# Three decoder sublayers in float32: products of split operands against plain float32 products in column tiles

## The chip, the cores and the metric

One core of a Trainium2 chip. The metric is the device time of one execution in microseconds (us), lower is better.

## The reference

32 sequences of 128 tokens, 256 features, 16 heads of 16. Three sublayers, each with a residual and a layer norm behind it:

```python
x = _layernorm(x + _L0_attn_ref(x, ...))          # causal self-attention
x = _layernorm(x + _L0_xattn_ref(x, ctx, ...))    # keys and values from ctx, a mask
x = _layernorm(x + _L0_ffn_ref(x, ...))           # attention + mixture of experts
# attention: q, k, v = x @ W + b; softmax(q k^T / 4) v; the first two then @ W_out + b_out
# experts:   gate = softmax(x @ W_gate + b_gate); the best 2 of 8
#            sum over the 8 of combine * (x @ W_experts[e] + b_experts[e])
```

Everything is float32.

## The kernel before, in words

The work is cut into items of two sequences (256 tokens): 16 items in each of three layers (the sublayers above), 48 in all. x stays in SBUF (`X`). Every step of an item has a kind and a planned time: `TIMES` gives the time of each kind relative to the item's start, `PERIOD` the distance of two items, `SHIFTS` corrections for single items. `ORDER` (line 158) sorts all steps by that time, and each engine walks through `ORDER` and does the steps that are its own, in that order, with waits on semaphores. So the order on an engine is fixed when the program is built, and steps of about three neighbouring items are interleaved.

The steps of an item: the transposed input ("in" loads it in layers 0 and 1; in layer 1 q comes from x and k and v from ctx; "xt" transposes x on TensorE in layers 1 and 2), the projections "q", "k", "v", the split of q and k in three bfloat16 parts (ScalarE and GpSimd), DMAs that stack the parts ("qs", "ks", on SP), "s1" with "max" (scores on TensorE, row maxima on VectorE), "maxt" (their transpose, into the stacks), "s2" with "exp" (the scores again, with the maximum taken off, then exponentials), "pv" (probabilities by values), "zT", "z", "zt" (transposes and the division), "out" (output projection, layers 0 and 1), and in layer 2 "gateT", "bias" (the combine weights transposed, and their product with the experts' biases) and eight "expert" steps with "combine" on VectorE.

The operands of the projections, the experts and the biases are split: ScalarE rounds a float32 tile to float32r (`x_high`, `c_high`, `z_high`, `piece_high`), VectorE subtracts that from the original (`x_low`, `c_low`, `z_low`, `piece_low`), and `three_pass` (line 512) sums high x high, high x low and low x high in PSUM:

```python
def three_pass(dst, lhs_h, lhs_l, rhs_h, rhs_l):
    for c in range(C):
        for k, (a, b) in enumerate(((lhs_h, rhs_h), (lhs_h, rhs_l), (lhs_l, rhs_h))):
            mm = pe.matmul(dst, a(c), b(c), start=(c == 0 and k == 0), stop=(c == C - 1 and k == 2))
```

C is 2, since the 256 input features are two chunks of 128 rows of the array. Each instruction has 128 stationary columns. A q, k or out step, and a v step of layers 0 and 1, is 12 such instructions with 256 moving columns; a v step of layer 2 (there are two an item) is 6 with 264; an expert step is 6 with 512. "pv" (`values`, line 643 on) already works otherwise: 16 products of plain float32, each with 32 stationary columns and 128 moving ones, dealt out over the array's four column tiles by `tile_position=(0, o)`. A plain float32 product is shown as two MATMUL instructions by the profile; one of the two is called a pass below. The first six products (line 521) only warm the engine up: plain float32, 32 stationary and 512 moving columns. Lines that matter below: 515 (`three_pass`), 531 (`output_bias`, plain float32 over the whole array), 659 ("pv"), 612 and 615 ("s1"), 636 and 639 ("s2"), 668, 677 and 540 (float32 transposes), 623 ("maxt", 32 stationary columns), 695 ("gateT"), 702 ("bias").

Of the kernel before, what the change touches and what calls it, by code (L numbers as in the profile page):

```python
# [7 lines left out]
F32 = mybir.dt.float32  # L8
F32R = mybir.dt.float32r
# [8 lines left out]
E = 8  # L18
# [24 lines left out]
BIAS_ROWS = 3 * E + 2  # L43
# [72 lines left out]
PIECE_TIMES = [(20.0, 50.0, 52.0), (54.0, 82.0, 84.0), (90.0, 114.0, 116.0), (120.0, 146.0, 148.0),  # L116
               (150.0, 178.0, 180.0), (182.0, 210.0, 212.0), (270.0, 300.0, 302.0), (304.0, 332.0, 334.0)]
# [35 lines left out]
def turn(n):  # L153
# [5 lines left out]
                for kind, times in TIMES[layer(n)].items() for part, t in enumerate(times)]  # L159
               + [(t, kind, j, 0) for j, times in enumerate(PIECE_TIMES)  # L160
                  for kind, t in zip(("wload", "whi", "wlo"), times)]
# [12 lines left out]
for _kind in TURN:  # L174
# [5 lines left out]
READER = {("xt", 0): ("xl", 0), ("q", 0): ("qe", 0), ("k", 0): ("ke", 0), ("v", 0): ("ve", 0), ("v", 1): ("ve", 1),  # L180
          ("maxt", 0): ("mt", 0), ("pv", 0): ("za", 0), ("pv", 1): ("za", 1), ("zT", 0): ("z", 0),
          ("zT", 1): ("z", 1), ("zt", 0): ("zl", 0), ("out", 0): ("sum", 0), ("gateT", 0): ("cbt", 0),
# [49 lines left out]
SPLIT_SLOTS = 3  # L232


def split_slot(name, n):
    l, p = divmod(n, NSTEP)
    if l == 1:
        return 2 if name == "x" else (p + 1) % 2
    return (p if l == 0 else 2 - p) % SPLIT_SLOTS


def last_reader(name, n):

    pieces = {0: [("q", 0), ("k", 0), ("v", 0)], 1: [("q", 0)] if name == "x" else [("k", 0), ("v", 0)],
              2: [("q", 0), ("k", 0), ("v", 1), ("expert", E - 1)]}[layer(n)]
    kind, part = max(pieces, key=lambda piece: WHEN[(piece[0], n, piece[1])])
    return kind, n, part


SPLIT_BEFORE = {}  # L250
_last = {}
for _, _kind, _n, _ in ORDER:
    if _kind in ("xh", "ch"):
        _use = (_kind[0], _n)
        SPLIT_BEFORE[_use] = _last.get(split_slot(*_use))
        assert SPLIT_BEFORE[_use] is None or WHEN[last_reader(*SPLIT_BEFORE[_use])] < WHEN[(_kind, _n, 0)], _use
        _last[split_slot(*_use)] = _use
# [5 lines left out]
def decoder(nc, t, out):  # L263
    with ExitStack() as stack:
# [6 lines left out]
        def bufs(name, n, shape, dt=F32):  # L271
# [3 lines left out]
        IN = bufs("in_t", 2, [P, C, TOK])  # L275
        SH = bufs("split_hi", SPLIT_SLOTS, [P, C, TOK], F32R)
        SL = bufs("split_lo", SPLIT_SLOTS, [P, C, TOK], F32R)
        ZH = sb("z_hi", [P, C, TOK], F32R)
        ZL = sb("z_lo", [P, C, TOK], F32R)
# [26 lines left out]
        CB = bufs("combine", 2, [P, PB, QUAD])  # L306
        CBH = sb("combine_hi", [P, PB, E], F32R)
        CBT = sb("combine_t", [QUAD, TOK], F32R)
        WH0, WL0 = sb("w_hi0", [P, C, 4 * D], F32R), sb("w_lo0", [P, C, 4 * D], F32R)
        WH1, WL1 = sb("w_hi1", [P, C, 4 * D], F32R), sb("w_lo1", [P, C, 4 * D], F32R)  # L310
        WH2, WL2 = sb("w_hi2", [P, C, 2 * D + VG], F32R), sb("w_lo2", [P, C, 2 * D + VG], F32R)
        WHE, WLE = sb("w_hi_experts", [P, C, 4 * D], F32R), sb("w_lo_experts", [P, C, 4 * D], F32R)
        WH, WL = [WH0, WH1, WH2], [WL0, WL1, WL2]
        STAGE = sb("stage", [P, C, 2 * D])
        IDB = sb("ident_b", [P, P], BF16)
        CONST = sb("consts", [P, 2 * P + E + 1])
        IDF = CONST[:, 0:P]
        IOTA = CONST[:, 2 * P:2 * P + E]
        LOW_ROWS = CONST[0:BIAS_ROWS, 2 * P + E:2 * P + E + 1]
# [5 lines left out]
        EB = sb("expert_bias", [BIAS_ROWS, D])  # L325
        EBH = sb("expert_bias_hi", [BIAS_ROWS, D], F32R)
        EBP = sb("expert_bias_parts", [BIAS_ROWS, D], F32R)
# [15 lines left out]
        first_hi, first_lo = sem("first_hi"), sem("first_lo")  # L343
        w_loaded, w_hi_done, w_lo_done = sem("w_loaded"), sem("w_hi_done"), sem("w_lo_done")
        in_loaded = [sem(f"in_loaded{j}") for j in range(2)]
# [4 lines left out]

        xt_psum, xh_done, xl_done, ch_done, cl_done = (
            sem(name) for name in ("xt_psum", "xh_done", "xl_done", "ch_done", "cl_done"))
        psum = {x: sem(f"{x}_psum") for x in "qk"}
        full_done, hi_done, rest_done, mid_done, low_done = (
# [44 lines left out]
        def bank(kind, n, part=0):  # L401
            return WB[BANK[(kind, n, part)]]

        def split_free(eng, name, n):

            use = SPLIT_BEFORE[(name, n)]
            if use is None:
# [317 lines left out]
        def _(act):  # L725
# [15 lines left out]
            def x_high(n, part):  # L741
                l = layer(n)
                if n == 0:
                    return
# [472 lines left out]
```

## Time and profile before

| | |
|---|---|
| median of 3 runs | 916.25 us (915.74 to 918.46) |
| span of the profiled execution, first to last instruction | 915.5 us |
| own time of the profiled execution | the page gives none beside its span |
| granted TensorE clock, mean | 0.994 of 2.4 GHz |
| busy: PE / weight loads / DVE / ACT / POOL | 96% / 81% / 84% / 64% / 47% |
| layer 0, layer 1, layer 2 run, roughly | 15 to 285, 285 to 540, 540 to 915 us |

PE is TensorE's matmul side, DVE VectorE, ACT ScalarE, POOL GpSimd, SP the engine that issues the DMAs. A matmul's shown duration contains some latency that the next one overlaps, so the distance from one start to the next is what it costs; a "busy" PE can be waiting a little.

### The profile page before, as it was taken

To read this page: it belongs to the slowest core of one execution; us is meant where nothing else is said; L and a number is where in the kernel's file an instruction comes from. 1 tells how busy PE (TensorE), PEld (TensorE's weight loads), DVE (VectorE), ACT (ScalarE), POOL (GpSimd) and SP (SyncE) were. 2 spreads that over 40 slices of the span, in tenths; PEclk is the share of its full clock that TensorE was granted. 3 is DMA by queue.
4 is the path that set the end of the run, shared out by engine and by line. 5 is a ranking of instruction groups with operands and counts; after the bars stand their busy time and mean duration, and the time that the engine had idled before them with its cause. 6 is when DMAs were issued, how large, how long until landed. Compare 5 with 4: busy or idle time off the path is not lost.

```text
span 915.5 us, 28485 instructions
## 1 busy us (share of the span) xinstructions
PE 875.7 (96%) x10018; PEld 745.9 (81%) x10018; DVE 767.5 (84%) x3508; ACT 587.5 (64%) x1211; POOL 427.0 (47%) x588
## 2 busy tenths in 40 slices
PE   7899899999999999999999999999999999999996
PEld 4688788888878888888888788888888888888874
DVE  2689787999888988888887888888888888888985
ACT  5578787888867878778787654444555544555533
POOL 7678787898774545445453322222222222222201
PEclk9999999999999999999999999999999999999999
DMA  5665565655544544444343322222222232322200
GB/s 177 171 167 164 142 177 147 165 152 152 150 114 119 149 114 117 129 115 125 107 126 92 80 54 72 83 82 83 83 83 83 82 83 83 83 81 74 78 28 25
DMA packets 98163, 100.47 MB, mean 110 GB/s; under 512 B 10701, under 2 KB 90599, under 8 KB 98023
## 3 DMA queue, kind: packets, MB, share of 16 engines
q1 hardware_dynamic: 98023, 98.66, 38.9%
q8 instruction: 81, 1.33, 0.6%
q14 instruction: 59, 0.48, 0.2%
HBM read 18.14 MB, written 4.19 MB: 24 GB/s over the span
## 4 chain that ended last, share of the span: by engine, by line
PE 73%; issue 7%; DMA 7%; ACT 5%; DVE 4%; SPq 1%; POOL 1%; ACTq 0%; POOLq 0%; DVEq 0%
PE work L515 38%; PE work L659 9%; PE scores L636 8%; PE max_scores L612 7%; DMA q_stack<-neg_max_t 5%; PE work L668 3%; PE scores L639 3%; ACT attn L819 2%; DMA q_stack<-q_parts 1%; PE work L540 1%; DVE max_scores L985 1%; SPq L442 1%; PE work L521 1%; ACT neg_max_t L813 1%; PE work L677 1%
## 5 line engine op out<-in xcount | busy, mean ns | idle before, releaser
L985 DVE CUSTOM_DVE_ANT_0 max_scores<-max_scores,mask_qk 128x128 f32<-128x128 f32 x872 | 223.3, 324 | 37.2 <-PE max_scores L612 37.1
L819 ACT ACTIVATE attn<-scores 128x512 f32<-128x512 f32 x384 | 215.8, 596 | 55.8 <-PE scores L636 49.2
L612 PE MATMUL max_scores<-k_stack,q_stack 126*128 126x128 bf16 x1536 | 145.8, 221 | 6.8 <-DMA q_stack<-q_parts 3.7
L636 PE MATMUL scores<-q_stack,k_stack 128*128 128x128 bf16 x1536 | 141.2, 220 | 11.2 <-DMA q_stack<-neg_max_t 7.7
L612 PEld LDWEIGHTS max_scores<-k_stack,q_stack 126*128 126x128 bf16 x1536 | 98.9, 98 | 40.2 <-issue 19.5
L1099 POOL TENSOR_TENSOR q_full<-q_full,q_parts 128x512 f32<-128x512 f32 x48 | 56.3, 1174 | 152.8 <-ACT q_parts L777 152.8
L1058 DVE SCALAR_TENSOR_TENSOR x_all<-work,combine,x_all 128x256 f32<-128x256 f32 x256 | 121.3, 479 | 6.6 <-PE work L515 1.9
L988 DVE TENSOR_REDUCE neg_max<-max_scores 128x4 f32<-128x512 f32 x166 | 112.3, 680 | 12.8 <-PE max_scores L615 9.9
L985 DVE DVE_READ_ACCUMULATOR2_ANT neg_max<- 128x1 f32 x872 | 122.9, 141 | 0.0
L636 PEld LDWEIGHTS scores<-q_stack,k_stack 128*128 128x128 bf16 x1536 | 96.7, 97 | 30.8 <-DMA q_stack<-neg_max_t 13.8
L515 PE MATMUL work<-split_hi,w_hi 128*128 128x256 f32 x384 | 115.7, 301 | 3.0 <-DVE split_lo L888 2.8
L515 PE MATMUL work<-w_hi,split_hi 128*128 128x256 f32 (+2 forms) x320 | 112.7, 352 | 0.0
L515 PE MATMUL work<-split_hi,w_lo 128*128 128x256 f32 x384 | 108.4, 282 | 0.0
L515 PE MATMUL work<-split_lo,w_hi 128*128 128x256 f32 x384 | 108.3, 282 | 0.0
L659 PE MATMUL work<-attn,v_ones 128*32 128x128 f32 x3072 | 103.8, 275 | 2.4 <-issue 1.4
L515 PE MATMUL work<-w_hi,split_lo 128*128 128x256 f32 (+2 forms) x320 | 104.4, 326 | 0.0
L515 PE MATMUL work<-w_lo,split_hi 128*128 128x256 f32 (+2 forms) x320 | 104.4, 326 | 0.0
L1141 POOL TENSOR_TENSOR var_eps<-mean_var,epsilon 128x2 f32<-128x2 f32 x48 | 13.2, 276 | 190.2 <-DVE mean_var L1025 190.2
L659 PEld LDWEIGHTS work<-attn,v_ones 128*32 128x32 f32 x3072 | 78.8, 110 | 22.6 <-issue 18.6
L1155 POOL TENSOR_SCALAR_AFFINE_SELECT attn<-attn 128x512 f32<-128x512 f32 x128 | 84.9, 684 | 19.8 <-ACT attn L819 19.4
L825 ACT ACTIVATE attn<-work 128x512 f32<-128x512 f32 x96 | 57.0, 594 | 54.7 <-PE work L659 54.4
L1106 POOL TENSOR_TENSOR q_parts<-q_full,q_parts 128x512 bf16<-128x512 f32 x48 | 55.7, 1160 | 63.2 <-ACT q_parts L783 63.2
(125 smaller groups left out, 2098.9 us busy)
## 6 DMA issues: line engine op xcount, KB each, us to landing
k_stack<-k_parts SPq DMA_DIRECT2D x288, 128.0 KB, 2.6
q_stack<-q_parts SPq DMA_DIRECT2D x288, 128.0 KB, 2.5
in_t<-in_xt SPq DMA_DIRECT2D x16, 256.0 KB, 3.1
x_all<-in_x SPq DMA_DIRECT2D x16, 256.0 KB, 3.0
in_t<-in_ct SPq DMA_DIRECT2D x16, 256.0 KB, 3.4
out<-x_all SPq DMA_DIRECT2D x16, 256.0 KB, 2.2
stage<-in_e SPq DMA_DIRECT2D x4, 512.0 KB, 5.1
stage<-in_qk SPq DMA_DIRECT2D x2, 512.0 KB, 4.3
```

Source lines behind the costliest of these rows:

```text
L515: mm = pe.matmul(dst, a(c), b(c), start=(c == 0 and k == 0), stop=(c == C - 1 and k == 2))
L612: mm = pe.matmul(dst[:, b, h2, :], head(QS, n, 2 * p + h2, b, ROWS), head(KS, n, 2 * p + h2, b, ROWS), start=(b + h2 == 0), stop=(b + h2 = ...
L636: mm = pe.matmul(dst[:, b, h2, :], head(KS, n, 2 * p + h2, b, rows), head(QS, n, 2 * p + h2, b, rows), start=(b + h2 == 0), stop=(b + h2 = ...
L659: mm = pe.matmul(dst[o:o + QUAD, p * P:(p + 1) * P], VA[n % VALUES][:, b, h * VH:h * VH + QUAD], attn("exp", n, 4 * f + p)[:, 2 * b + h2, ...
L819: act.activation(attn("exp", n, p)[:, :, :], SS[g % 2][:, :, :, :].rearrange("k b h q -> k (b h) q"), ACT.Exp).then_inc(probs_done, 1)
L825: act.activation(attn("za", n, f)[:, :, :].rearrange("p k q -> p (k q)"), bank("pv", n, f)[:, :], ACT.Copy).then_inc(za_done[f], 1)
L985: ins = dve.tensor_tensor_reduce(scores, scores, MQ[l][:, :], -1.0, HUGE, ALU.add, ALU.min, NM[n % 2][:, b, h:h + 1])
L988: ins = dve.tensor_reduce(NM[n % 2][:, :, 2 * p:2 * p + 2], SM[g % 2][:, :, :, :], AX.X, ALU.max, negate=True)
L1058: ins = dve.scalar_tensor_tensor(out=x, in0=src[:, half * D:(half + 1) * D], scalar=CB[n % 2][:, b, e:e + 1], in1=x, op0=ALU.mult, op1=ALU ...
L1099: pool.tensor_tensor(FULL[x][:, :, :], FULL[x][:, :, :], PART[x][:, 0, :, :], ALU.subtract).then_inc(rest_done[x], 1)
L1106: pool.tensor_tensor(PART[x][:, 2, :, :], FULL[x][:, :, :], PART[x][:, 1, :, :], ALU.subtract).then_inc(low_done[x], 1)
L1155: pool.affine_select(probs, probs, [[0, 2 * PB], [1, P]], ALU.is_ge, 0.0, base=0, channel_multiplier=-1).then_inc(causal_done, 1)
```

## The change

`three_pass` becomes `product`: plain float32 operands, and each product cut in four of 32 stationary columns, one for each column tile.

```diff
-            def three_pass(dst, lhs_h, lhs_l, rhs_h, rhs_l):
+            def product(dst, lhs, rhs):
+
                 for c in range(C):
-                    for k, (a, b) in enumerate(((lhs_h, rhs_h), (lhs_h, rhs_l), (lhs_l, rhs_h))):
-                        mm = pe.matmul(dst, a(c), b(c), start=(c == 0 and k == 0), stop=(c == C - 1 and k == 2))
+                    for o in range(0, P, QUAD):
+                        mm = pe.matmul(dst[o:o + QUAD, :], lhs(c)[:, o:o + QUAD], rhs(c), start=(c == 0), stop=(c == C - 1),
+                                       tile_position=(0, o), skip_group_check=True)
                 return mm
...
                 for b in range(PB):
-                    mm = pe.matmul(dst[:, b * D:(b + 1) * D], CBT[0:BIAS_ROWS, b * P:(b + 1) * P], EBP[:, :],
-                                   start=True, stop=True)
+                    for o in range(0, P, QUAD):
+                        mm = pe.matmul(dst[o:o + QUAD, b * D:(b + 1) * D], CBT[:, b * P + o:b * P + o + QUAD], EB[:, :],
+                                       start=True, stop=True, tile_position=(0, o))
                 mm.then_inc(eb_psum, 1)
```

The splits go: on ScalarE `piece_high`, `c_high` and the layer-0 part of `x_high`; on VectorE `first_low`, `x_low`, `c_low`, `z_low`, `piece_low`, two of the four operations that end the combine weights. ScalarE's copies out of PSUM stay ("xh" in layers 1 and 2, "zh"), now into plain float32. Weights are loaded straight to their place, each piece with a semaphore of its own and without a wait; the inputs into a ring of six buffers (`XT`, before two loading buffers and three pairs of split ones), where a load waits for the last product that reads its buffer:

```diff
-                m = n - 2
-                sp.wait_ge(xl_done if m < NSTEP else cl_done, turn(m))
-                sp.dma_start(IN[n % 2][:, :, :], t["xt" if n < NSTEP else "ct"][n % NSTEP]).then_inc(in_loaded[n % 2], 16)
+                if n >= 4:
+                    sp.wait_ge(in_loaded[n % 4], 16 * (n // 4))
+                ring_free(sp, "in", n)
+                sp.dma_start(XT[RING_SLOT[("in", n)]][:, :, :], t["xt" if n < NSTEP else "ct"][n % NSTEP]).then_inc(in_loaded[n % 4], 16)
...
-PIECE_TIMES = [(20.0, 50.0, 52.0), (54.0, 82.0, 84.0), (90.0, 114.0, 116.0), (120.0, 146.0, 148.0),
-               (150.0, 178.0, 180.0), (182.0, 210.0, 212.0), (270.0, 300.0, 302.0), (304.0, 332.0, 334.0)]
+PIECE_TIMES = [20.0, 26.0, 90.0, 96.0, 150.0, 156.0, 270.0, 276.0]
```

The kinds that are left keep their planned times, except the weight loads (above) and the input loads ("in") of layer 0, which go from -76.28 to -62.0. On PE, DVE, ACT and POOL the order of the steps that are left is what it was. Two places on PE show it; x8 and x16 count products, each of which the profile will show as two passes.

PE in layer 2, between the transposed gates of an item and the next expert product. Before (the product's other three instructions follow and repeat the three):

```order
L695 MATMUL work<-consts,combine 32x128 x2
L659 MATMUL work<-attn,v_ones 32x128 x16
L702 MATMUL work<-expert_bias_parts,combine_t 128x256 x2
L636 MATMUL scores<-q_stack,k_stack 128x128 x8
L612 MATMUL max_scores<-k_stack,q_stack 128x128 x4
L668 MATMUL work<-consts,attn 128x128 x4
L515 MATMUL work<-w_hi,split_hi 128x512
L515 MATMUL work<-w_lo,split_hi 128x512
L515 MATMUL work<-w_hi,split_lo 128x512
```

With the change:

```order
L679 MATMUL work<-consts,combine 128x128 x2
L644 MATMUL work<-attn,v_ones 32x128 x16
L687 MATMUL work<-expert_bias,combine_t 32x256 x8
L621 MATMUL scores<-q_stack,k_stack 128x128 x8
L597 MATMUL max_scores<-k_stack,q_stack 128x128 x4
L653 MATMUL work<-consts,attn 128x128 x4
L500 MATMUL work<-w_experts,x_t 32x512 x8
```

The order of the steps is the same; the expert step is 8 products of 32 stationary columns in place of 6 of 128, and the bias step 8 in place of 2.

PE in layer 1, around an output projection (stationary z, moving weights). Before (nine more of line 515 follow):

```order
L612 MATMUL max_scores<-k_stack,q_stack 128x128 x4
L515 MATMUL work<-w_hi,z_hi 128x256
L515 MATMUL work<-w_lo,z_hi 128x256
L515 MATMUL work<-w_hi,z_lo 128x256
L515 MATMUL work<-w_hi,z_hi 128x256
```

With the change:

```order
L597 MATMUL max_scores<-k_stack,q_stack 128x128 x4
L500 MATMUL work<-w,z_t 32x256 x16
L621 MATMUL scores<-q_stack,k_stack 128x128 x4
L624 MATMUL scores<-mask_kq,ident_b 128x512
L597 MATMUL max_scores<-k_stack,q_stack 128x128 x4
```

Here a step in column tiles now stands between steps that use the whole array.

## Rows read from the trace of the kernel before

**Rows 1.** The page: busy time of each engine, and the granted clock in 40 slices.
```profile
PE 875.7 (96%) x10018; PEld 745.9 (81%) x10018; DVE 767.5 (84%) x3508; ACT 587.5 (64%) x1211; POOL 427.0 (47%) x588
PEclk9999999999999999999999999999999999999999
```
**Rows 2.** The page: the chain that ended last, shares of the span.
```profile
PE 73%; issue 7%; DMA 7%; ACT 5%; DVE 4%; SPq 1%; POOL 1%; ACTq 0%; POOLq 0%; DVEq 0%
```
**Rows 3.** Stretches of layers 0, 1 and 2: length, then busy us (instructions) by engine.
```profile
40.00:270.00 230.00, 216.23 (x2956) 193.36 (x2953) 198.66 (x1055) 185.34 (x373) 189.81 (x271) 1.00 0.55 153
290.00:510.00 220.00, 217.12 (x2774) 187.27 (x2773) 186.19 (x1137) 170.98 (x345) 104.07 (x139) 1.00 0.44 118
570.00:820.00 250.00, 248.21 (x2410) 208.34 (x2410) 222.89 (x728) 126.43 (x278) 64.07 (x84) 1.00 0.29 81
```
**Rows 4.** The same stretches, line 515 alone: busy PE (instructions), busy weight loads.
```profile
570.00:820.00 250.00, 179.26 (x878) 135.09 (x878) 1.00 0.29 81
290.00:510.00 220.00, 93.51 (x672) 82.77 (x670) 1.00 0.44 118
40.00:270.00 230.00, 99.10 (x720) 88.15 (x720) 1.00 0.55 153
```
**Rows 5.** Timeline of PE in layer 2: start us, us, what (xcount).
```profile
700.85 0.40 PE L515 MATMUL work<-w_hi_experts,split_lo 128*128 128x512 f32 x1
701.17 1.08 PE L659 MATMUL work<-attn,v_ones 128*32 128x128 f32 x32
702.07 0.27 PE L623 MATMUL work<-ident_b,neg_max_parts 128*32 128x128 bf16 x2
702.28 0.50 PE L515 MATMUL work<-w_hi_experts,split_hi 128*128 128x512 f32 x1
...
703.30 0.39 PE L515 MATMUL work<-w_lo_experts,split_hi 128*128 128x512 f32 x1
703.53 0.40 PE L515 MATMUL work<-w_hi_experts,split_lo 128*128 128x512 f32 x1
703.76 0.60 PE L668 MATMUL work<-consts,attn 128*128 128x128 f32 x4
```
**Rows 6.** Timeline of PE: output projection in layer 1, v step and projection in layer 2.
```profile
407.38 0.36 PE L515 MATMUL work<-w_hi,z_hi 128*128 128x256 f32 x1
...
408.88 0.40 PE L636 MATMUL scores<-q_stack,k_stack 128*128 128x128 bf16 x4
...
707.64 0.37 PE L515 MATMUL work<-w_hi,split_hi 128*128 128x264 f32 x1
...
708.45 0.40 PE L515 MATMUL work<-w_hi_experts,split_hi 128*128 128x512 f32 x1
...
712.22 0.28 PE L515 MATMUL work<-split_hi,w_hi 128*128 128x256 f32 x1
...
713.64 0.40 PE L515 MATMUL work<-w_hi,split_hi 128*128 128x512 f32 x1
```
**Rows 7.** Timeline of PE: plain float32 passes before this change, warm-up and output bias.
```profile
7.77 2.31 PE L521 MATMUL work<-v_ones 128*32 128x512 f32 x5
...
154.67 0.59 PE L531 MATMUL work<-w_lo,col_bias 128*128 128x256 f32 x2
155.10 0.60 PE L531 MATMUL work<-w_hi,col_bias 128*128 128x256 f32 x2
155.53 0.60 PE L531 MATMUL work<-w_lo,col_bias 128*128 128x256 f32 x2
```
**Rows 8.** Timeline of PE in layer 2: "pv", "bias", and what follows.
```profile
719.09 1.08 PE L659 MATMUL work<-attn,v_ones 128*32 128x128 f32 x32 [0.16 <-issue]
720.10 0.50 PE L702 MATMUL work<-expert_bias_parts,combine_t 26*128 26x256 f32 x2
720.53 0.62 PE L636 MATMUL scores<-q_stack,k_stack 128*128 128x128 bf16 x8
```
**Rows 9.** Groups on DVE that go: busy us, mean ns, idle before and its releaser.
```profile
L1015 DVE TENSOR_TENSOR z_lo<-work,z_hi 128x512 fp32r<-128x512 f32 x32 | 22.1, 690 | 5.7 <-ACT z_hi L846 5.5
L891 DVE TENSOR_TENSOR split_lo<-work,split_hi 128x512 fp32r<-128x512 f32 x32 | 21.9, 686 | 3.3 <-ACT split_hi L752 3.2
L888 DVE TENSOR_TENSOR split_lo<-in_t,split_hi 128x512 fp32r<-128x512 f32 x16 | 18.4, 1152 | 2.8 <-ACT split_hi L749 2.8
L933 DVE TENSOR_TENSOR split_lo<-in_t,split_hi 128x512 fp32r<-128x512 f32 x16 | 12.2, 761 | 0.3 <-ACT split_hi L757 0.2
```

More of the change, by code:

```diff
@@ L40 @@
 VG = D + E
-BIAS_ROWS = 3 * E + 2
+BIAS_ROWS = E + 1
 VH = DH + 1
@@ L159 @@
                 for kind, times in TIMES[layer(n)].items() for part, t in enumerate(times)]
-               + [(t, kind, j, 0) for j, times in enumerate(PIECE_TIMES)
-                  for kind, t in zip(("wload", "whi", "wlo"), times)]
+               + [(t, "wload", j, 0) for j, t in enumerate(PIECE_TIMES)]
                + [(t, kind, l, 0) for l, times in enumerate(BIAS_TIMES) for kind, t in zip(("bo", "bor"), times)])
@@ L175 @@
     assert list(TURN[_kind]) == sorted(TURN[_kind]), _kind
-READER = {("xt", 0): ("xl", 0), ("q", 0): ("qe", 0), ("k", 0): ("ke", 0), ("v", 0): ("ve", 0), ("v", 1): ("ve", 1),
+READER = {("xt", 0): ("xh", 0), ("q", 0): ("qe", 0), ("k", 0): ("ke", 0), ("v", 0): ("ve", 0), ("v", 1): ("ve", 1),
           ("maxt", 0): ("mt", 0), ("pv", 0): ("za", 0), ("pv", 1): ("za", 1), ("zT", 0): ("z", 0),
-          ("zT", 1): ("z", 1), ("zt", 0): ("zl", 0), ("out", 0): ("sum", 0), ("gateT", 0): ("cbt", 0),
+          ("zT", 1): ("z", 1), ("zt", 0): ("zh", 0), ("out", 0): ("sum", 0), ("gateT", 0): ("cbt", 0),
           ("bias", 0): ("eb", 0)}
@@ L247, in last_reader, with assign_ring @@
     return kind, n, part
[L250 to L257, printed above, removed]
+def assign_ring():
+    slot, before = {}, {}
+    free_at, last = [-1e9] * RING, [None] * RING
+    for t, kind, n, _ in ORDER:
+        if kind not in ("in", "xh"):
+            continue
+        j = min(range(RING), key=lambda i: free_at[i])
+        assert free_at[j] <= t, (kind, n, t, free_at)
+        slot[(kind, n)], before[(kind, n)] = j, last[j]
+        reader_kind, m, part = last_reader(n, kind)
+        free_at[j], last[j] = WHEN[(reader_kind, m, part)] + 0.01, (kind, n)
+    return slot, before
+RING_SLOT, RING_BEFORE = assign_ring()
 STACKS = 3
@@ L342, in decoder @@
         first_loaded = [sem(f"first_loaded{j}") for j in range(2)]
-        first_hi, first_lo = sem("first_hi"), sem("first_lo")
-        w_loaded, w_hi_done, w_lo_done = sem("w_loaded"), sem("w_hi_done"), sem("w_lo_done")
-        in_loaded = [sem(f"in_loaded{j}") for j in range(2)]
+        w_loaded = [sem(f"loaded_{piece}") for piece in PIECES]
+        in_loaded = [sem(f"in_loaded{j}") for j in range(4)]
         x_loaded = [sem(f"x_loaded{j}") for j in range(4)]
@@ L402, in bank, with ring_free @@
             return WB[BANK[(kind, n, part)]]
-        def split_free(eng, name, n):
-            use = SPLIT_BEFORE[(name, n)]
+        def ring_free(eng, kind, n):
+            use = RING_BEFORE[(kind, n)]
             if use is None:
                 return
-            kind, m, part = last_reader(*use)
-            done = {"expert": e_psum, "q": psum["q"], "k": psum["k"], "v": v_psum[part % PB]}[kind]
-            eng.wait_ge(done, count(kind, m, part) if kind == "expert" else turn(m) if kind == "v" and part else m + 1)
+            before, m = use
+            rkind, m, part = last_reader(m, before)
+            done = {"expert": e_psum, "q": psum["q"], "k": psum["k"], "v": v_psum[part % PB]}[rkind]
+            eng.wait_ge(done, count(rkind, m, part) if rkind == "expert" else turn(m) if rkind == "v" and part else m + 1)
         def pair(n):
@@ L502, in _ @@
             sp.wait_ge(bias_loaded, 16)
+            for j in range(4):
+                sp.wait_ge(in_loaded[j], 16 * 2 * NSTEP // 4)
         @block.tensor
@@ L524, in output_bias @@
                 if l == 0:
-                    pe.wait_ge(first_lo, 2)
-                else:
-                    pe.wait_ge(w_lo_done, PIECES.index("vo1") + 1)
-                dst = mine("bo", l)
-                for c in range(C):
-                    for k, w in enumerate((WH[l], WL[l])):
-                        mm = pe.matmul(dst[:, 0:D], COLB[:, l, 2, c:c + 1].to_broadcast([P, P]),
-                                       w[:, c, 3 * D:4 * D].bitcast(F32), start=(c + k == 0), stop=(c + k == C))
+                    pe.wait_ge(first_loaded[1], 16)
+                    pe.wait_ge(bias_loaded, 16)
+                else:
+                    loaded("vo1")
+                mm = product(mine("bo", l)[:, 0:D], lambda c: COLB[:, l, 2, c:c + 1].to_broadcast([P, P]),
+                             lambda c: W[l][:, c, 3 * D:4 * D])
                 mm.then_inc(bo_psum, 1)
@@ L544, in source @@
             def source(n):
-                s = split_slot("c" if layer(n) == 1 else "x", n)
-                return SH[s], SL[s]
+                return XT[RING_SLOT[("in" if layer(n) < 2 else "xh", n)]]
             def source_ready(n):
-                if layer(n) == 1:
-                    pe.wait_ge(cl_done, turn(n))
-                else:
-                    pe.wait_ge(xl_done, n + 1)
-            def feature_major(x, n, hi, lo):
+                if layer(n) < 2:
+                    pe.wait_ge(in_loaded[n % 4], 16 * (n // 4 + 1))
+                else:
+                    pe.wait_ge(xh_done, n - NSTEP + 1)
@@ L567, in feature_major @@
                 mm.then_inc(psum[x], 1)
             def q(n, part):
-                pe.wait_ge(xl_done, n + 1)
-                s = split_slot("x", n)
-                feature_major("q", n, SH[s], SL[s])
+                if layer(n) == 1:
+                    pe.wait_ge(xh_done, n - NSTEP + 1)
+                    feature_major("q", n, XT[RING_SLOT[("xh", n)]])
+                else:
+                    source_ready(n)
+                    feature_major("q", n, source(n))
             def k(n, part):
@@ L708, in expert @@
                 if turn(n) == 1 and b == 0:
-                    pe.wait_ge(w_lo_done, PIECES.index(f"e{g}") + 1)
-                (hi, lo), (wh, wl, o, width) = source(n), piece_to[f"e{g}"]
+                    loaded(f"e{g}")
+                src = source(n)
                 source_ready(n)
-                mm = three_pass(mine("expert", n, u)[:, :],
-                                lambda c: hi[:, c, b * P:(b + 1) * P], lambda c: lo[:, c, b * P:(b + 1) * P],
-                                lambda c: wh[:, c, o:o + width], lambda c: wl[:, c, o:o + width])
+                mm = product(mine("expert", n, u)[:, :], lambda c: src[:, c, b * P:(b + 1) * P], lambda c: WE[g][:, c, :])
                 mm.then_inc(e_psum, 1)
@@ L845, in z_high @@
                 act.wait_ge(zt_psum, n + 1)
-                act.activation(ZH[:, :, :].rearrange("p c t -> p (c t)"), bank("zt", n)[:, :], ACT.Copy).then_inc(zh_done, 1)
-            work = {"va": v_copy, "whi": piece_high, "xh": x_high, "ch": c_high, "qe": q_full, "ke": k_full, "qh": q_high, "kh": k_high,
+                act.activation(ZT[:, :, :].rearrange("p c t -> p (c t)"), bank("zt", n)[:, :], ACT.Copy).then_inc(zh_done, 1)
+            work = {"va": v_copy, "xh": x_high, "qe": q_full, "ke": k_full, "qh": q_high, "kh": k_high,
                     "qm": q_middle, "km": k_middle, "gexp": gate_exps, "mt": max_t, "exp": probs, "za": z_aug, "zh": z_high, "norm": normalise}
@@ L1076, in moe_statistics @@
                 statistics(n)
-            work = {"bor": bias_sum, "wlo": piece_low, "xl": x_low_later, "cl": c_low, "ve": v, "gtop": gate_top, "max": row_max,
-                    "nm": max_parts, "z": z_tokens, "zl": z_low, "sum": out_sum, "cbt": gate_t,
+            work = {"bor": bias_sum, "ve": v, "gtop": gate_top, "max": row_max,
+                    "nm": max_parts, "z": z_tokens, "sum": out_sum, "cbt": gate_t,
                     "eb": expert_bias, "combine": combine, "zadd": z_add, "stat": moe_statistics}
@@ L1187 @@
     consts = np.concatenate([np.eye(P), np.tril(np.ones((P, P))),
-                             np.tile(np.arange(E), (P, 1)), (np.arange(P)[:, None] // E == 1) | (np.arange(P)[:, None] == 3 * E + 1)], axis=1).astype(np.float32)
+                             np.tile(np.arange(E), (P, 1))], axis=1).astype(np.float32)
     row = np.concatenate([a(L0_attn_b_proj), a(L0_xattn_bo), a(L0_ffn_b_gate)])
@@ L1205 @@
         "vg2": weight(w2[:, 2 * D:], a(L0_ffn_W_gate)),
-        "eb": np.concatenate([a(L0_ffn_b_experts)] * 3 + [a(L0_ffn_b_qkv)[None, 2 * D:]] * 2), "rows": rows, "cols": cols, "consts": consts,
+        "eb": np.concatenate([a(L0_ffn_b_experts), a(L0_ffn_b_qkv)[None, 2 * D:], np.zeros((P - BIAS_ROWS, D), np.float32)]), "rows": rows, "cols": cols, "consts": consts,
     }
```

192 lines of the change are left out of this document (49 added, 143 removed), and 25 rows, old and new, of tables (SHIFTS, TIMES).

## The prediction

> **What bounds the kernel now.** I read the page's busy times first. PE is busy for 96% of the span, at a granted clock of nine tenths or more of 2.4 GHz in every slice, DVE for 84% [rows 1]. The reader should see that only PE has no room as an average. The chain of what ended last is PE for 73% [rows 2]. The stretches say where: in layer 2 PE is busy 248.2 of 250 us, in layer 1 217.1 of 220, in layer 0 216.2 of 230 [rows 3]. Line 515 alone, the products that change, is 179 of the 250 us of layer 2 and some 43% of the other two [rows 4]. An item has 48 instructions of that line in layers 0 and 1 and 84 in layer 2, so the counts in [rows 4] make 15, 14 and 10.45 items: an item takes 15.3, 15.7 and 23.9 us. PE's visible idle time is 0.9, 0.2 and 0.2 us of these.
>
> So the question is what a product costs on PE. Work that goes from other engines gives back only what PE waits for them.
>
> **What a product costs, old and new.** Old: an expert step starts at 702.28, the next step at 703.76, 1.48 us for six instructions that are 0.23 us apart; directly behind another product, without the start, it is 6 x 0.23 = 1.40 [rows 5]. A q or k step in layer 2 takes 713.64 - 712.22 = 1.42 us, an output projection in layer 1 1.50, a v step of 264 columns 0.81 [rows 6].
>
> New: plain float32. Two rows show it without the new form. The output bias does two passes of 256 columns in 155.53 - 155.10 = 0.43 us, 0.215 a pass over the whole array [rows 7]. It shows 0.60 us for the pair, so a shown duration holds 0.17 us more than the spacing. The warm-up, with 32 stationary columns like the new products, shows five passes of 512 columns in 2.31 us; less 0.17 that is 0.43 a pass [rows 7]. So a pass of plain float32 takes 0.84 ns a column, two clocks at 2.4 GHz, with 32 stationary columns as with 128, and a product takes two passes: four clocks a column, where the three split products took three and a little.
>
> Do the four tiles run side by side? "pv" has 32 passes of 128 columns in 702.07 - 701.17 = 0.90 us [rows 5]: 0.113 for each round of four. One pass of 128 columns alone would be half of 0.215, 0.108. So four tiles cost what one does, and nothing less. Tiling by itself takes nothing off the stream, since 128 stationary columns at once would cost the same 0.215.
>
> - Projection (q, k, out, v of layers 0 and 1): 16 products, 32 passes, 8 rounds x 0.215 = 1.72 us, against 1.42 to 1.50.
> - v step of layer 2: 4 rounds x 0.222 = 0.89 against 0.81.
> - Expert step: 4 rounds x 0.43 = 1.72 against 1.48, or 1.40 for the three of eight that stand right behind another product.
> - Bias step: 720.53 - 720.10 = 0.43 now [rows 8]; 8 products, 4 rounds x 0.215 = 0.86.
>
> The Trainium skill (TensorE: Matmul & The Clock Gate, Part 3, the measured speedups of packing) gives 2.38 times for three column tiles, not 3. By that the rounds would be a quarter longer, and the sum some 130 us more; the row of "pv" speaks against it.
>
> **Going in and out of the tiles.** The last expert instruction starts at 700.85 and "pv" at 701.17: 0.32, where 0.23 is the spacing; entering costs 0.09 us. "pv" followed by a step of 32 stationary columns takes 0.90 [rows 5], followed by one over the whole array 1.01 [rows 8]: leaving costs 0.11. So each stretch of tiled steps pays 0.20. In the order an item of layer 2 has two such stretches before and seven now, one of layer 1 three and five, one of layer 0 two and five (the whole program 114 and 272).
>
> **Sum by item.** Layer 2: experts 5 x 0.24 + 3 x 0.32 = 2.2, q and k 2 x 0.30 = 0.6, v 2 x 0.08 = 0.2, bias 0.4, five stretches 1.0: 4.3 us with rounding, x 16 = 69 us. PE has no idle time there to take it. Layer 1: 4 x 0.22 = 0.9, two stretches 0.4: 1.3. Layer 0: 0.9 and three stretches: 1.5. Here some of it fills waits. The visible idle is 0.9 us an item in layer 0 and 0.2 in layer 1, and DVE loses a 1.15 and a 0.69 us subtraction an item in layer 0, 0.76, 0.69 and 0.69 in layer 1 [rows 9], which were in front of the projections on an engine busy for 13.2 and 13.3 us an item [rows 3]. I let half of the idle be filled in layer 0 and most of it in layer 1: +1.0 and +1.1 an item, 16 and 18 us.
>
> Costed at nothing: the dropped DVE and ACT work itself (it ran beside PE; DVE falls to 11.4, 11.2 and 20.6 us an item, far under PE); ACT's copies stay; the loads and the ring, since transfers are a share of 0.55 or less of the DMA engines [rows 3] and a ring load waits only for products planned long before, but behind such a wait stand the stacks of q and k on SP, and if it is late PE's scores are next; the start, since the warm-up fills PE to 7.77 + 2.31 = 10.08 us either way; and the transposed gates, 128 stationary columns for 32 (the stream is the same 128 columns). Bounds for these together, which no row gives: from -5 to +15 us.
>
> Sum: 69 + 18 + 16 = +103 on the span of 915.5 gives 1018.5; the median of the runs is 0.75 above the span, so **1019 us**.
>
> Low end: layer 0's 0.9 us fits in its idle time, layer 1 pays 0.7, layer 2 its 3.3 without stretches: 11 + 53 = +64, **980**. High end: all is paid, 24 + 21 + 69, each of the 12 tiled steps of a layer 2 item loses another 0.03 us to the skew of its tiles (6), and late transfers 15: +135, **1052**.
>
> **Rivals.**
> *Faster: "pv" is bound by issue, not by its stream.* 0.90 us for 32 passes is 28 ns a pass. If that is the price of issuing a weight load and a matmul, and the tiles would stream faster, then passes of 256 columns might cost little more. At 0.028 a pass a projection is 0.90 us, an expert step 0.45, and DVE becomes the bound in layer 2 at 20.6 us an item: 3.3 x 16 = 53 us saved, and in layers 0 and 1 some 4 x 0.6 less the stretches, 1.4 to 2, 45 us: about **820 us**. It decides from the point where a round of 512 columns is under (1.45 - 0.1) / 4 = 0.34 us and one of 256 under 0.16. For it: issue and stream give the same figure at 128 columns, so "pv" can't tell. Against: the warm-up passes have 32 stationary columns and take 0.43 us, with nothing to issue in between [rows 7]. What remains is that a single tile might be slower than four. The Trainium skill has this rule too (the same page, on the 56 ns gap): starts are never closer than about 25 ns. Here it would turn the sign of my forecast. 8%.
> *The slack takes more.* PE fills waits that the modelled ends hide, and the freed DVE shortens the others, in layers 0 and 1 down to nothing: 915.5 + 50 = 966. 5%.
> *New waits.* The order keeps times planned for shorter products, so PE arrives later at what SP, ACT and DVE expect, or a ring load holds up the stacks: 1 to 2 us an item in one layer, 1055 to 1080. Against: PE is the last in nearly all chains, and the others only get more room. 6%.
> *The tiles don't overlap fully* where all four stream the same columns, which "pv" doesn't do: at a quarter more per round 0.43 us on 288 long steps and 0.22 on 32 v steps, 1150; with two at a time over 1400. 3%.
>
> **Chances.** A measurement of this kernel can tell about 0.3%, 3 us. The forecast (PE pays for four clocks a column and the changes of tiling) has 78% and gives 980 to 1052. The rest is above. Faster 0.08; within 0.3% 0.01, between the cases; slower 0.91. The range of 980 to 1052 leaves out about 2 in 10.
>
> **What would show it.** Per round: about 0.215 us at 256 columns and 0.43 at 512 in the timeline, an isolated projection near 1.9 us from start to start with entry and exit, an expert step the same. Item distances of 16.3, 16.8 and 28.2 us. PE busy 97% or more and DVE near 67% of a longer span. It is wrong if 32 passes of 256 columns take about 0.9 us or well over 1.8, if layer 2's items come closer than 26 us apart, or if PE has new idle time in front of scores, released by DMAs of the stacks.

## The result, and the profile after

The changed kernel takes 1027.35 us (1027.08 to 1027.88, 4 runs) where the kernel before took 916.0 (4 runs): a ratio of 1.120, 95% interval 1.118 to 1.122. The forecast was 1019 us in a range of 980 to 1052. The profiled execution has a span of 1025.6 us.

The page of the changed kernel, busy time by engine, granted clock, and the chain by engine and by line:

```profile
PE 998.5 (97%) x15058; PEld 588.2 (57%) x15058; DVE 712.0 (69%) x3351; ACT 570.8 (56%) x1169; POOL 414.3 (40%) x588
PEclk9999999999999999999999999999999999999999
PE 89%; issue 6%; ACT 2%; POOL 1%; DMA 1%; DVE 1%; SPq 1%; ACTq 0%; POOLq 0%; DVEq 0%
PE work L500 50%; PE max_scores L597 9%; PE work L644 8%; PE scores L621 8%; PE work L653 4%; PE scores L624 3%; PE work L526 2%; PE work L662 1%; PE work L687 1%; ACT attn L777 1%; PE work L509 1%; SPq L425 1%; PE max_scores L600 1%; DMA q_stack<-neg_max_t 0%; PE work L608 0%
```

Against [rows 1, 2] PE has gained 123 us of busy time and 16 points of the chain, DVE has lost 55 us and is now idle for almost a third of the span. The stretches of the three layers (length, then busy PE, weight loads, DVE, ACT, POOL, the clock, the DMA share, GB/s):

```profile
40.00:285.00 245.00, 237.13 (x4068) 161.72 (x4069) 170.90 (x999) 172.62 (x344) 178.75 (x267) 1.00 0.52 144
325.00:560.00 235.00, 234.78 (x3864) 160.39 (x3861) 164.66 (x1100) 164.22 (x333) 98.19 (x135) 1.00 0.40 106
650.00:930.00 280.00, 280.00 (x3768) 137.75 (x3771) 211.23 (x631) 116.37 (x252) 57.63 (x79) 1.00 0.24 67
```

In layer 0 PE was busy for 94% and is for 97%; layer 1 went from 99% [rows 3] to 99.9%, and this stretch of layer 2 has no idle time left. The waits that grew most are on the other side: ScalarE's exponentials now wait 94.6 us for the scores (49.2 before), and VectorE's row maxima 87.6 (37.1 before).

What a product costs now is read from PE's timeline. Layer 2, with two transposes of the gates (line 679) that are one item apart:

```profile
822.14 0.39 PE L679 MATMUL work<-consts,combine 128*128 128x128 f32 x2
822.46 1.08 PE L644 MATMUL work<-attn,v_ones 128*32 128x128 f32 x32
823.35 1.05 PE L687 MATMUL work<-expert_bias,combine_t 128*32 128x256 f32 x16
824.33 0.62 PE L621 MATMUL scores<-q_stack,k_stack 128*128 128x128 bf16 x8
...
840.99 0.39 PE L621 MATMUL scores<-q_stack,k_stack 128*128 128x128 bf16 x4
841.31 1.92 PE L500 MATMUL work<-w_experts,x_t 128*32 128x512 f32 x16
843.05 1.91 PE L500 MATMUL work<-x_t,w 128*32 128x256 f32 x32
844.77 1.90 PE L500 MATMUL work<-w_experts,x_t 128*32 128x512 f32 x16
846.49 1.91 PE L500 MATMUL work<-x_t,w 128*32 128x256 f32 x32
848.22 1.90 PE L500 MATMUL work<-w_experts,x_t 128*32 128x512 f32 x16
850.05 0.62 PE L597 MATMUL max_scores<-k_stack,q_stack 126*128 126x128 bf16 x8
850.51 0.39 PE L621 MATMUL scores<-q_stack,k_stack 128*128 128x128 bf16 x4
850.73 0.39 PE L679 MATMUL work<-consts,combine 128*128 128x128 f32 x2
```

Between two tiled steps a projection takes 844.77 - 843.05 = 1.72 us and an expert step 1.72, exactly eight and four rounds of the working; the first of a stretch takes 1.74, and in it the four tiles start 7 ns apart, one after another. Entering is 0.32 - 0.23 = 0.09 us (840.99 to 841.31, for four score matmuls that take 0.23), and the last step before scores takes 1.83 in place of 1.72: 0.11 to leave. The bias step is 0.98, 0.87 and 0.11. An item of layer 2 takes 850.73 - 822.14 = 28.59 us; 28.2 was forecast. In the middle of layer 1 the distance is 17.1 us (forecast 16.8), in layer 0 16.1, or 16.4 on average (16.3).

Where the 110 us of span came in, by the last statistics of each layer on DVE. Before:

```profile
286.24 0.18 DVE L1025 BATCH_NORM_AGGREGATE mean_var<-bn_stats 128x2 f32<-128x6 f32 x1
...
545.19 0.18 DVE L1025 BATCH_NORM_AGGREGATE mean_var<-bn_stats 128x2 f32<-128x6 f32 x1
...
910.03 0.18 DVE L1025 BATCH_NORM_AGGREGATE mean_var<-bn_stats 128x2 f32<-128x6 f32 x1
```

After:

```profile
307.56 0.18 DVE L931 BATCH_NORM_AGGREGATE mean_var<-bn_stats 128x2 f32<-128x6 f32 x1
...
585.30 0.18 DVE L931 BATCH_NORM_AGGREGATE mean_var<-bn_stats 128x2 f32<-128x6 f32 x1
...
1019.92 0.18 DVE L931 BATCH_NORM_AGGREGATE mean_var<-bn_stats 128x2 f32<-128x6 f32 x1
```

Layer 0 with the start is 21 us later, layer 1 adds 40.1 - 21.3 = 19, layer 2 109.9 - 40.1 = 70. The forecast had 16, 18 and 69.

### The profile page after: what moved, and what is told of

The parts are those of the page before. It is cut to its first block, busy times and chain, and to the rows that moved or that the text cites. A ratio compares the mean times of both kernels' runs of the same rounds, so it can differ in the third digit from the quotient of the medians.

```text
span 1025.6 us, 38303 instructions
## 1 busy us (share of the span) xinstructions
PE 998.5 (97%) x15058; PEld 588.2 (57%) x15058; DVE 712.0 (69%) x3351; ACT 570.8 (56%) x1169; POOL 414.3 (40%) x588
## 4 chain that ended last, share of the span: by engine, by line
PE 89%; issue 6%; ACT 2%; POOL 1%; DMA 1%; DVE 1%; SPq 1%; ACTq 0%; POOLq 0%; DVEq 0%
PE work L500 50%; PE max_scores L597 9%; PE work L644 8%; PE scores L621 8%; PE work L653 4%; PE scores L624 3%; PE work L526 2%; PE work L662 1%; PE work L687 1%; ACT attn L777 1%; PE work L509 1%; SPq L425 1%; PE max_scores L600 1%; DMA q_stack<-neg_max_t 0%; PE work L608 0%
## 5 line engine op out<-in xcount | busy, mean ns | idle before, releaser
L897 DVE CUSTOM_DVE_ANT_0 max_scores<-max_scores,mask_qk 128x128 f32<-128x128 f32 x872 | 224.0, 324 | 87.7 <-PE max_scores L597 87.6
L777 ACT ACTIVATE attn<-scores 128x512 f32<-128x512 f32 x384 | 216.1, 596 | 105.1 <-PE scores L621 94.6
L500 PE MATMUL work<-w_experts,x_t 128*32 128x512 f32 x2048 | 244.6, 596 | 0.0
L500 PE MATMUL work<-x_t,w 128*32 128x256 f32 x3072 | 185.2, 381 | 1.0 <-ACT attn L783 1.0
L500 PEld LDWEIGHTS work<-x_t,w 128*32 128x32 f32 x3072 | 94.5, 110 | 77.6 <-issue 26.3
L500 PEld LDWEIGHTS work<-w_experts,x_t 128*32 128x32 f32 x2048 | 61.9, 109 | 94.6 <-issue 84.0
L621 PEld LDWEIGHTS scores<-q_stack,k_stack 128*128 128x128 bf16 x1536 | 98.2, 97 | 30.1 <-issue 18.8
L1046 POOL TENSOR_TENSOR var_eps<-mean_var,epsilon 128x2 f32<-128x2 f32 x48 | 9.4, 197 | 227.5 <-DVE mean_var L931 227.5
L500 PE MATMUL work<-w,x_t 128*32 128x256 f32 (+1 forms) x1536 | 97.1, 384 | 0.1
L644 PEld LDWEIGHTS work<-attn,v_ones 128*32 128x32 f32 x3072 | 81.2, 110 | 23.7 <-issue 19.1
L1060 POOL TENSOR_SCALAR_AFFINE_SELECT attn<-attn 128x512 f32<-128x512 f32 x128 | 79.4, 638 | 34.6 <-ACT attn L777 34.6
L918 DVE RECIPROCAL z_recip<-work 128x8 f32<-128x8 f32 x192 | 26.6, 180 | 76.6 <-PE work L653 76.6
```

What stands on the lines that cost most here:

```text
L500: mm = pe.matmul(dst[o:o + QUAD, :], lhs(c)[:, o:o + QUAD], rhs(c), start=(c == 0), stop=(c == C - 1), tile_position=(0, o), skip_group_ch ...
L621: mm = pe.matmul(dst[:, b, h2, :], head(KS, n, 2 * p + h2, b, rows), head(QS, n, 2 * p + h2, b, rows), start=(b + h2 == 0), stop=(b + h2 = ...
L644: mm = pe.matmul(dst[o:o + QUAD, p * P:(p + 1) * P], VA[n % VALUES][:, b, h * VH:h * VH + QUAD], attn("exp", n, 4 * f + p)[:, 2 * b + h2, ...
L777: act.activation(attn("exp", n, p)[:, :, :], SS[g % 2][:, :, :, :].rearrange("k b h q -> k (b h) q"), ACT.Exp).then_inc(probs_done, 1)
L897: ins = dve.tensor_tensor_reduce(scores, scores, MQ[l][:, :], -1.0, HUGE, ALU.add, ALU.min, NM[n % 2][:, b, h:h + 1])
L1060: pool.affine_select(probs, probs, [[0, 2 * PB], [1, P]], ALU.is_ge, 0.0, base=0, channel_multiplier=-1).then_inc(causal_done, 1)
```

## The experiments

The theory is the prediction's: PE's stream of four clocks a column, plus the way in and out of the tiles, and nothing for the splits that went. The first four runs take these three apart, and e7_splits_and_bias mends the one among them that misled.

**e1_full: the tiles alone undone.** Plain float32 stays, over the whole array, the bias step too.

```diff
-                    for o in range(0, P, QUAD):
-                        mm = pe.matmul(dst[o:o + QUAD, :], lhs(c)[:, o:o + QUAD], rhs(c), start=(c == 0), stop=(c == C - 1),
-                                       tile_position=(0, o), skip_group_check=True)
+                    mm = pe.matmul(dst, lhs(c), rhs(c), start=(c == 0), stop=(c == C - 1))
```

> The changed kernel with its plain float32 products over the whole array (128 stationary columns, one product in place of four tiled ones; the bias step too). My theory (the stream of four clocks a column sets the price, and the tiles only add the way in and out): a projection stays at 8 passes of 0.216 us = 1.73 and an expert step at 1.72; 158 tiled stretches of 0.2 to 0.23 us go, and the first weight load of a step may cost 0.05: 985 to 1005 us. Rival (the tiles are what makes plain float32 pay, by running side by side faster than the whole array): slower than 1027. Rival (the number of instructions costs, 15058 matmuls against 10018): well under 980.

Measured: 998.99 us (998.51 to 1000.04, 4 runs), 1.087 of the kernel before (1.082 to 1.092). Its timeline in layer 2:

```profile
708.81 1.94 PE L499 MATMUL work<-w_experts,x_t 128*128 128x512 f32 x4
710.59 1.89 PE L499 MATMUL work<-x_t,w 128*128 128x256 f32 x8
712.31 1.88 PE L499 MATMUL work<-w_experts,x_t 128*128 128x512 f32 x4
714.03 1.89 PE L499 MATMUL work<-x_t,w 128*128 128x256 f32 x8
```

A step takes 1.72 us again, now with 8 or 4 passes in place of 32 or 16. Both rivals are out. The stream is the same with and without tiles, and the number of instructions adds nothing to the length of a step (9082 matmuls here, 15058 in the changed kernel). The tiles are worth 1027.35 - 998.99 = 28 us, all of it loss: over the 158 stretches that they add, 0.18 us each. That is a little under the 0.20. A likely part of the difference is that the whole array pays 0.06 at the start of a stretch (1.78 for the first step above, 1.72 for the next), where its first weights are loaded; no run tests this. The larger part of the change's cost, 999 - 918 = 81 us, is plain float32 itself, less what the dropped splits give back (e7_splits_and_bias, below).

**e2_tiles_outer: the order within a product.**

```diff
-                for c in range(C):
-                    for o in range(0, P, QUAD):
+                for o in range(0, P, QUAD):
+                    for c in range(C):
```

> The changed kernel with the two loops of the product swapped, so that both chunks of one column tile are issued before the next tile's. Theory: the engine overlaps four tiles only when neighbouring instructions are of different tiles; with four passes of one tile in a row a projection would take up to 32 x 0.216 / 1.3 us, so far above 1100 us in all. Rival (each tile has its own queue and goes on by itself): within 1% of 1027.

Measured: 1036.2 us in one run (before 917.68), 0.9% above the changed kernel. My theory missed and the rival's range holds. In its timeline the steps in the middle of a stretch keep their length:

```profile
706.71 1.96 PE L500 MATMUL work<-x_t,w 128*32 128x256 f32 x32
708.44 1.97 PE L500 MATMUL work<-w_experts,x_t 128*32 128x512 f32 x16
710.15 1.98 PE L500 MATMUL work<-x_t,w 128*32 128x256 f32 x32
711.88 1.97 PE L500 MATMUL work<-w_experts,x_t 128*32 128x512 f32 x16
713.78 0.62 PE L597 MATMUL max_scores<-k_stack,q_stack 126*128 126x128 bf16 x8
```

1.73, 1.71, 1.73 us: a tile that has work goes on beside the others even when its instructions don't alternate with theirs. Only the end is longer, 1.90 for the last step against 1.83. The four starts of a round of 512 columns lie 31 ns apart here, 7 ns in the changed kernel; that the tiles begin and end later one behind the other would explain the 9 us, and one run doesn't fix its size.

**e3_switch_only: the way in and out of the tiles alone.** The split products stay as they were; a tiny matmul of 32 stationary columns stands in front of each step from the fourth item on. It names no tile position, nor does "maxt", which has 32 stationary columns as well. There are 308 of these; 34 of them stand behind a step with 32 stationary columns, so some 275 stretches are added.

```diff
+                if n > 2 and kind in ("q", "k", "v", "out", "expert"):
+                    pe.matmul(bank(kind, n, part)[0:QUAD, 0:QUAD], IDB[:, 0:QUAD], IDB[:, 0:QUAD], start=True, stop=True,
+                              skip_group_check=True)
```

> The kernel before, its split products untouched, with one extra bfloat16 matmul of 32 stationary and 32 moving columns in front of each q, k, v, out and expert step from the fourth item on; it writes a corner of the bank that the step then overwrites. That adds about 275 stretches in a column tile and hardly any stream. Theory: each costs 0.2 to 0.25 us on PE, 55 to 69 us, of which layers 0 and 1 may hide some: 955 to 985 us. Rival (changing the tiling is free, and the 0.09 and 0.11 us around the values step are something else of that step): under 925 us.

Measured: 982.77 us (981.87 to 983.12, 4 runs), 1.070 of the kernel before (1.065 to 1.075), in the expected range. Its timeline, a projection and an expert step side by side in layer 2:

```profile
701.34 0.28 PE L518 MATMUL work<-split_lo,w_hi 128*128 128x256 f32 x1
701.46 0.28 PE L518 MATMUL work<-split_hi,w_lo 128*128 128x256 f32 x1
701.66 0.19 PE L511 MATMUL work<-ident_b 128*32 128x32 bf16 x1
701.78 0.51 PE L518 MATMUL work<-w_hi,split_hi 128*128 128x512 f32 x1
702.13 0.39 PE L518 MATMUL work<-w_lo,split_hi 128*128 128x512 f32 x1
702.36 0.39 PE L518 MATMUL work<-w_hi,split_lo 128*128 128x512 f32 x1
```

A matmul of 32 moving columns, which would stream in some 0.01 us (an estimate from 0.22 for 512 columns of bfloat16), puts 0.20 between the last product and itself where 0.12 is the spacing, and 0.12 behind itself; and the next weights come late (0.35 to the second pass, 0.23 after that). The 65 us over 275 added stretches are 0.24 us each, the late weights included. So a stretch has a price of its own, which needs no stream: the 0.2 us stands around the values step, the new steps and this dummy.

**e4_splits_kept and e7_splits_and_bias: the dropped splits.** The kernel before with all its splits, but one plain float32 product of the high parts (low parts left out); e7_splits_and_bias has the bias step in plain float32 as well.

```diff
-                    for k, (a, b) in enumerate(((lhs_h, rhs_h), (lhs_h, rhs_l), (lhs_l, rhs_h))):
-                        mm = pe.matmul(dst, a(c), b(c), start=(c == 0 and k == 0), stop=(c == C - 1 and k == 2))
+                    mm = pe.matmul(dst, lhs_h(c).bitcast(F32), rhs_h(c).bitcast(F32), start=(c == 0), stop=(c == C - 1))
```

> The kernel before with all its splits on ScalarE and VectorE, but each product is one plain float32 product of the high parts over the whole array; the two products with low parts are left out. PE's stream is that of e1_full. Theory: dropping the splits is worth little, since PE is the bound: within 1% of e1_full. Rival (the removed VectorE and ScalarE work pays back a good part of what the products cost): over 2% above e1_full.

> e4_splits_kept with the bias step in plain float32 too, so that its stream on PE is that of e1_full and the splits are the only difference. In the traces an item of layers 0 and 1 takes 0.3 us longer in e4_splits_kept than in e1_full and one of layer 2 0.54 less, which the bias step explains. Theory: 16 x 0.5 = 8 us above e4_splits_kept, 1005 us, so the splits cost about 6 us. Rival (the splits cost nothing, the difference in layers 0 and 1 is made up in layer 2): 999 us.

Measured: 997.64 us (996.82 to 998.3) and 1007.91 us (1006.9 to 1008.22), 4 runs each; e1_full, with the same stream as the second, has 998.99. So the first comparison alone would have misled: it seemed to say that the splits are free, when the cheaper bias step (0.43 us for 0.97) had hidden them. With that gone they cost 9 us, 0.9%, a little more than the 6 expected. The two kernels also differ in how weights and inputs are loaded and in the transposed gates (32 or 128 stationary columns), so the 9 us hold these too. Against the kernel before, e7_splits_and_bias puts the products alone, with the bias step, at 1008 - 918 = 90 us. The stretch of layer 1 of e7_splits_and_bias, then of e1_full:

```profile
325.00:560.00 235.00, 232.81 (x2524) 186.68 (x2526) 188.72 (x1119) 168.33 (x342) 100.41 (x134) 1.00 0.39 105
```
```profile
325.00:560.00 235.00, 234.53 (x2579) 189.21 (x2577) 166.04 (x1080) 166.62 (x336) 99.94 (x138) 1.00 0.40 107
```

In the same time e1_full gets 2579 matmuls done and the other 2524. DVE spent 23 us more there, and PE stood idle for 2.2 us against 0.5; the rest of the difference is probably in waits that the modelled ends cover. From the last statistics of one layer to those of the next, the extra time is 5.0 us in layer 1 and 1.7 in layer 2; in layer 0, from its first item's to its last's, it is 1.5.

**e5_one_product and e8_two_products: less stream than before.** The kernel before with high x high alone, and with high x high and high x low. The edit below is that of the second, without the `stop` of the last product, which changes with it; what each leaves out is in its expectation.

```diff
-                    for k, (a, b) in enumerate(((lhs_h, rhs_h), (lhs_h, rhs_l), (lhs_l, rhs_h))):
+                    for k, (a, b) in enumerate(((lhs_h, rhs_h), (lhs_h, rhs_l))):
```

> The kernel before with its splits, but each product is one float32r product of the high parts (one clock a column); the two with low parts are left out. Against e4_splits_kept only the form of the pass changes, from four clocks a column to one. Theory (PE's stream is the price): PE stops being the bound, a projection falls from 1.73 to about 0.5 us and an expert step from 1.72 to 0.5, and VectorE with 13, 13 and 21 us an item binds: 800 to 850 us. Rival (waits between the engines hold the time, not the stream): above 880 us.

> The kernel before with two of its three products (high x high and high x low); low x high is left out. It stands between the kernel before and e5_one_product, where the granted clock fell to 0.85 in layer 2 and an item there took 24.8 us, more than the 23.9 of the kernel before with three times the stream. Theory: in e5_one_product PE's gaps brought the half clock, and that ate the gain; with two products PE is denser, the clock stays near full and layer 2 comes to 21.5 to 23 us an item: 850 to 885 us, faster than e5_one_product (897) with more work. Rival (waits between VectorE and PE set layer 2 whatever the clock): 895 to 910 us.

Measured: 897.15 us (896.25 to 899.07) and 897.62 us (894.82 to 899.32), 4 runs each, 0.978 and 0.977 of the kernel before. Against e4_splits_kept the one-clock pass is worth 100 us, so the pass is the price between these two. But both theories missed, and both results lie in the range of the rival, by which waits between the engines hold the time. Layer 2 of e5_one_product, then of e8_two_products:

```profile
570.00:800.00 230.00, 168.91 (x1628) 123.90 (x1628) 197.76 (x634) 109.11 (x240) 55.62 (x75) 0.85 0.28 78
```
```profile
570.00:800.00 230.00, 197.43 (x1918) 156.90 (x1921) 202.74 (x655) 112.11 (x249) 57.59 (x76) 0.93 0.29 80
```

DVE is busy for 86 and 88%, PE for 73 and 86%, and the granted clock is down to 0.85 and 0.93. Over the whole program, in e8_two_products PE waits for the combine weights, 30.1 us in 16 waits, where the kernel before had 2.2 us in two:

```profile
PE work L695 <- DVE combine L974: 30.1, 16, 3.1
```

In the stretches above nearly all of PE's waits of note are for DVE: in e5_one_product 25.9 us for additions into `x_all`, 17.5 for the combine weights and 12.5 for row maxima, in e8_two_products 18.5 for the combine weights and 10.6 for the additions. So at 24 us an item layer 2 is held by DVE's results, for which PE waits in a fixed order, and not by PE's stream alone. It even got longer: from the last statistics of layer 1 to those of layer 2 the kernel before takes 364.8 us, e5_one_product 376.0 and e8_two_products 370.6. The 20 us that the two gain come from layers 0 and 1 alone. My clock theory did not come out: with a third of the products back the clock rose and the time stayed. How much of each run the half clock costs stays open, since in both runs gaps and clock come together and none has the one without the other.

**e6_wide_max: fewer stretches.** If a stretch costs 0.2 us, the kernel before can lose some. In layer 1 the transpose of the row maxima (32 stationary columns) stands alone; padded with zeros to 128 it needs no tile. Its buffer becomes four times as wide and is cleared once at the start.

```diff
+                    wide = 4 if layer(n) == 1 else 1
+                    mm = pe.transpose(dst[0:wide * MAX_PARTS * H, b * P // 2:(b + 1) * P // 2].bitcast(BF16),
+                                      NMB[:, b, 0:wide * MAX_PARTS, :, :].rearrange("p k h c -> p (k h c)"), IDB[:, :])
```

> The kernel before; in layer 1, where the transpose of the row maxima stands alone between steps over the whole array, its stationary operand is padded with zeros from 32 to 128 columns. 16 tiled stretches go and no work on the path is added. Theory: 16 x 0.19 = 3 us less, 0.996 to 0.998 of the kernel before. Rival (a stretch that short costs nothing, or its place is taken by a wait): 0.999 to 1.001.

Measured: 916.49 us (913.93 to 918.54, 12 runs) against 917.98 (17 runs), a ratio of 0.998 (0.996 to 0.999). Its timeline, behind that of the kernel before:

```profile
418.60 0.28 PE L515 MATMUL work<-w_hi,split_lo 128*128 128x256 f32 x1
418.80 0.28 PE L623 MATMUL work<-ident_b,neg_max_parts 128*32 128x128 bf16 x2
419.02 0.66 PE L668 MATMUL work<-consts,attn 128*128 128x128 f32 x4
419.43 0.36 PE L515 MATMUL work<-split_hi,w_hi 128*128 128x256 f32 x1
```

```profile
418.75 0.28 PE L515 MATMUL work<-w_hi,split_lo 128*128 128x256 f32 x1
418.87 0.28 PE L624 MATMUL work<-ident_b,neg_max_parts 128*128 128x128 bf16 x2
418.99 0.61 PE L669 MATMUL work<-consts,attn 128*128 128x128 f32 x4
419.50 0.36 PE L515 MATMUL work<-split_hi,w_hi 128*128 128x256 f32 x1
```

The transpose comes 0.12 us after the last product in place of 0.20, and what follows 0.12 later in place of 0.22. Of these 0.18 us the next step gives back a part: the float32 transposes take 0.51 us, 0.41 before, which looks like the wait for ScalarE's copy of "pv" showing up. The size is that of the expectation, but the interval touches the rival's 0.999, and neither the profiled span (916.0) nor layer 1 in that profile (259.6 us, 259.0 before) shows it; so the gain is not shown beyond these spacings. It is the only complete kernel here that is not slower than the kernel before.

## Why the prediction was right

- *PE is the bound.* Right for what grows: every layer grew by about what PE's stream and stretches say, and the dropped work, 55 us of it on DVE, bought 9.
- *Two passes a product, two clocks a column each, four tiles side by side.* Right to the hundredth: 1.72 for a projection and 1.72 for an expert step. The rows that carried it were two small uses of plain float32 in the kernel before, the warm-up and the output bias [rows 7]; the "pv" row alone could not tell stream from issue. The rival of issue is refuted by the trace of the change: 16 passes of 512 columns take as long as 32 of 256. Passes of different tiles start 7 ns apart there, so no floor of 25 ns between starts binds them. The rival of tiles that don't overlap fully falls with the same rows. Of the 2.38 times for three column tiles in the Trainium skill (TensorE: Matmul & The Clock Gate, Part 3) the trace shows nothing: four tiles here take 1.72 us, as long as the whole array does in e1_full.
- *0.09 in and 0.11 out.* Right: the same figures stand in the timeline after. On average a stretch costs 0.18 us by e1_full and 0.24 by e3_switch_only, where weights that come late add to it.
- *The sum.* 103 us forecast, 110 measured on the span. Layers 1 and 2 came within 1 us, layer 2 partly by luck: in its middle an item grew by 28.59 - 23.88 = 4.7 us where 4.3 was forecast, 75 us over 16 items, but the first and last items, which mix with layer 1 and the end, grew by less. The term that was mis-sized is layer 0: 16 us, where 21 came. Its items 2 to 16, before and after (from the last statistics of item 1 to those of item 16):

```profile
59.79:286.33 226.54, 212.52 (x2882) 189.86 (x2881) 195.89 (x1044) 182.28 (x366) 182.03 (x263) 1.00 0.55 152
61.44:307.65 246.21, 238.44 (x4083) 162.02 (x4079) 170.82 (x1005) 173.28 (x345) 175.43 (x263) 1.00 0.52 141
```

The visible idle time fell from 14.0 to 7.8 us, about the half that I let be filled. But PE's busy time rose by 25.9 us, 1.7 an item where my products and stretches made 1.5; whether this is stream or waits that count as busy stays open. The other 1.65 us came before the first item was done, in the start, which I had put at nothing.
- *The dropped work costed at nothing.* Too low: e7_splits_and_bias puts it at 9 us, with the loads. Only in the idle time that I let be filled was something allowed for it, 1.0 and 1.1 us an item in place of 1.5 and 1.3: 11 us, 8 in layer 0 and 3 in layer 1. Of these 11, some 5 came: the two layers together grew by 40 of the full 45. By e7_splits_and_bias the work is worth 1.5 us in layer 0, 5.0 in layer 1 and 1.7 in layer 2, where nothing was allowed. That 9 and 11 are close is luck.
- *New waits.* None of note behind the start: the profile lists no wait of PE for inputs or weights. At the start PE waits 6.0 us for the stacks of q (until 24.73), and the first item's last statistics come at 61.44 in place of 59.79. In front of the transposes of line 662 there are 13 gaps of 0.3 us, 3.7 in all, in which it waits for nothing that the profile shows.
- *Slips in the working.* "New waits" of 1 to 2 us an item in one layer would give 1035 to 1051 us, inside the range, and not 1055 to 1080: the prices of that rival did not follow from its condition. The high end adds up to 1051. The median of the runs lies 1.8 us above the profiled span after the change, 1 more than I added. None of these decides the result.

## What to carry to other kernels

Cost a change of matmul form by passes times clocks a column, read from the smallest use of that form that the trace already has; four clocks a column of plain float32 lose here against three split products of one clock, although the splits go with them. Column tiles have something to give where each product has no more than 32 stationary columns to offer ("pv": four passes in 0.113 us, against 0.108 for one of 128 columns over the whole array); to cut 128 columns in four gives the same stream and adds about 0.2 us for each stretch of tiled work among whole-array work. When an experiment drops one thing, make sure that nothing else differs: here a bias step hid the whole effect.

## What the runs showed that I had not expected

Column tiles run on independently of the order in which they are issued: all passes of a tile in a row cost 1% in one run, not a factor. And a kernel can be bound in one direction only: a third more stream cost 9% (e1_full), a third or two thirds less gained 2%, all of it in layers 0 and 1. In layer 2 DVE's results stood right behind PE, the order was the one planned around the old lengths, and the granted clock sank to 0.85 when PE had gaps; no run tells these three apart. Lastly, a split float32r pass of 512 columns is spaced by 0.23 us, where a bfloat16 pass of 512 takes 0.22 (line 639 in the kernel before); why, I did not try.
